# Fewer register loads in the expert loop, expert outputs added up by scattering DMAs, and expert weights split by GpSimd in 137 small pieces

## The chip, the cores and the metric

The kernel runs on one core of a Trainium2 chip. The metric is the device time of one execution in microseconds (us), lower is better. The kernel before takes 1826.67 us (median of three runs, 1822.92 to 1840.09). The profiled execution took 1827.34 us, of which 1825.6 us is the span that the trace shows.

## The reference, cut to what matters

Input x is 2048 tokens (4 blocks of 512) by 512 features, all float32.

```python
# first half: mamba fallback and MLP on the layer-normed x
h  = rmsnorm(x);  xp, z = split(h @ W_in.T)                 # 512 -> 2 x 1024
y  = silu(causal_conv4(xp) + conv_b) * silu(z);  x1 = x + y @ W_out.T
x2 = x1 + relu(rmsnorm(x1) @ W_mlp1.T) @ W_mlp2.T           # 512 -> 2048 -> 512
# second half: mixture of experts on layernorm(x2), added to x2
probs = softmax(f @ gate_w.T);  idx = top_k(probs + gate_b, 6) of 16 experts
for e in range(16):                                          # hidden width 352
    out_e = (silu(f @ w1[e].T + b1[e]) * (f @ w3[e].T + b3[e])) @ w2[e].T + b2[e]
    y += c[:, e] * out_e                                     # c is 0 where e is not chosen
z = shared expert of width 704, same form;   return x + y + z
```

Each token goes to 6 of 16 experts, 12,288 token-expert pairs in all. The kernel keeps float32 accuracy with float16 matmuls: every operand is split into a high and a low float16 part, and each product is three matmuls (high by high, high by low, low by high). Weights, which arrive in float32, have to be split the same way: multiply by 64, round to float16 (high), subtract (low).

## The kernel before, in words

**Units.** The dense work is 88 units. A unit is an up half (TensorE line 604, 24 matmuls into the PSUM tile `ring`) and a down half (line 615, 12 or 24 matmuls into `downs`). Units 0 to 31 are the mixer, 32 to 63 the MLP, 64 to 75 the first half of the shared expert, and 76 to 87, the second half of the shared expert, come last. `plan()` writes out by hand one list of steps that every engine walks in order, so a step that waits on an engine holds up all that stands behind it there. The down half of unit n stands ahead of the up half of unit n+2. At the end of a run of units of one token block, VectorE adds `downs` to `acc` (line 1349), and TensorE waits for that before the next run.

**Splitting of weights.** The weights of the dense units are split by ScalarE (high, line 820) and VectorE (low, line 1010). The 16 experts' weights and the shared expert's second half go the same way in 70 pieces (64 of 1088 columns, 6 of 768), during units 32 to 62: SyncE loads a piece to `staged` (line 423), ScalarE and VectorE write its parts to `moe`, SyncE stores them in DRAM as `e_split` (line 435). The steps "low" and "turn" store the normed rows (`f_rows`) and transpose them; "G", "P" and "places" are gate, ranks and the place of every token-expert pair in a table in DRAM. GpSimd writes this table with 96 indirect DMAs (line 551).

**Slots.** Between unit 75 and unit 76 come 111 slots of 128 token-expert pairs, each of one expert. For slot s GpSimd copies a column of the table (line 565) and gathers the 128 rows (line 568); ScalarE's queue transposes them (line 843); TensorE does 24 matmuls up (line 691) and, two slots later, 9 down (line 705); VectorE adds biases and multiplies (lines 1249, 1254, 1258, 1263), ScalarE applies silu and rounds (lines 848, 855), its queue transposes the hidden rows (line 868). VectorE scales the output (line 1271) to `rows`, and ScalarE's queue stores it in `y_rows` (line 860). Where slot s is found is read from a table in SBUF, `slot_row`, with `value_load`: TensorE reads two entries (the buffer that holds the expert's weights, and how many loads must have landed) ahead of each up half and again ahead of each down half. Weights of the experts go through three buffers that SyncE fills (lines 470 and 477).

**Tail.** After the slots, 96 gathers of 128 rows (line 591) bring the outputs back token by token, six per token, and VectorE adds each with its weight to `acc` (line 1293). These steps stand between the last 12 units. The last block is then added and stored.

## Time and profile before

| part of the span | us | TensorE busy | VectorE busy | ScalarE busy | GpSimd busy |
|---|---|---|---|---|---|
| 200 to 300 (mixer) | 100 | 96.91 | 70.31 | 52.65 | 0 |
| 400 to 500 (MLP, pieces) | 100 | 91.32 | 50.98 | 35.90 | 0 |
| 650 to 700 (end of MLP, gate) | 50 | 28.07 | 22.33 | 13.18 | 26.64 |
| 1400 to 1600 (slots) | 200 | 169.64 | 80.74 | 29.30 | 35.34 |
| 1700 to 1826 (tail) | 126 | 76.51 | 74.56 | 11.62 | 75.21 |

The profiled execution took 1827.34 us, its span is 1825.6 us. Over the span TensorE is busy 1494.8 us (82%), VectorE 906.9 (50%), ScalarE 464.6 (25%), GpSimd 336.0 (18%), at a mean granted clock of 0.944. The table is to be read by stage: TensorE is nearly full in the mixer and the slots and about 60% busy in the tail. "Idle before, releaser" in the rows below is the time in which the engine did nothing before an instruction, and what ended it; "issue" means that the profile shows nothing that it waited for.

### The profile page before, as it was taken

What the parts mean: (1) busy time and instruction counts of PE and PEld (TensorE: products, weight loads), DVE (VectorE), ACT (ScalarE), POOL (GpSimd) and SP (SyncE); (2) the same over time, 40 slices, a digit from 0 to 9 for tenths busy, and PEclk for the clock granted to TensorE, in tenths of its full rate; (3) what the DMA queues carried; (4) which work ended last, traced back from release to release, by engine and by line L of the source; (5) the groups of instructions that cost most, each with busy time, mean ns of one, the idle gap of its engine ahead of it and who ended that gap; (6) DMA issues with size and microseconds to landing.
All of it is one profiled execution on the core that took longest, in us unless ns stands there. A gap on an engine that the chain in (4) does not pass through costs nothing.

```text
span 1825.6 us, 27334 instructions
## 1 busy us (share of the span) xinstructions
PE 1494.8 (82%) x7579; PEld 735.1 (40%) x7580; DVE 906.9 (50%) x1691; ACT 464.6 (25%) x665; POOL 336.0 (18%) x430
## 2 busy tenths in 40 slices
PE   4789999989998759788788887886888888888873
PEld 2334444443343324333444443443444444444331
DVE  6766677555545546466343343432343344345565
ACT  4654455333324333321111111110111111111110
POOL 0000000000000051464111111110111211114665
PEclk9899999999999879898899999997999999999987
DMA  4211000578775864223867669999858756556557
GB/s 146 74 41 47 24 24 25 180 244 288 241 243 195 252 156 136 64 47 129 218 150 187 155 153 254 260 211 229 212 147 216 185 144 148 139 146 168 159 162 230
DMA packets 312422, 293.47 MB, mean 161 GB/s; under 512 B 236276, under 2 KB 237812, under 8 KB 311336
## 3 DMA queue, kind: packets, MB, share of 16 engines
q1 hardware_dynamic: 53736, 153.81, 25.6%
q10 hardware_dynamic: 238896, 84.25, 21.9%
q0 software_dynamic: 19728, 54.59, 11.2%
q8 instruction: 37, 0.61, 0.1%
q14 instruction: 25, 0.20, 0.0%
HBM read 161.79 MB, written 75.68 MB: 130 GB/s over the span
## 4 chain that ended last, share of the span: by engine, by line
PE 44%; DVE 19%; DMA 16%; issue 9%; ACT 7%; ACTq 2%; POOL 1%; SPq 1%; POOLq 0%; DVEq 0%
PE ring L691 20%; PE downs L705 11%; PE ring L604 8%; PE downs L615 5%; DMA staged<-w_moe 5%; DMA moe<-rows 3%; DMA rows<-y_rows,out_i 3%; DVE tmp L1055 3%; DVE moe L1010 2%; DVE acc L1349 2%; ACTq L909 2%; DMA rows<-f_rows,tokens_now 2%; DVE weights L1010 2%; POOL rows L591 1%; ACT moe L820 1%
## 5 line engine op out<-in xcount | busy, mean ns | idle before, releaser
L691 PE MATMUL ring<-weights,moe 128*128 x2664 | 425.5, 317 | 122.3 <-issue 108.5
L604 PE MATMUL ring<-xt,weights 128*128 128x512 f16 x2048 | 477.9, 386 | 15.6 <-DVE h L1062 9.2
L615 PE MATMUL downs<-weights,hidden 128*128 128x512 f16 x1408 | 351.8, 401 | 86.9 <-DVE acc L1349 54.8
L691 PEld LDWEIGHTS ring<-weights,moe 128*128 128x128 f16 x2664 | 257.9, 99 | 304.3 <-issue 173.9
L604 PEld LDWEIGHTS ring<-xt,weights 128*128 128x128 f16 x2048 | 202.4, 99 | 264.9 <-issue 18.2
L705 PE MATMUL downs<-weights,hidden 128*128 x999 | 239.4, 386 | 20.3 <-DMA weights<-e_split 8.7
L615 PEld LDWEIGHTS downs<-weights,hidden 128*128 128x128 f16 x1408 | 142.0, 102 | 277.0 <-issue 91.2
L551 POOL DMA_INDIRECT token_at<-token_no,table_i x96 | 101.4, 1057 | 739.4 <-DVE table_i L1163 711.4
L1249 DVE SCALAR_TENSOR_TENSOR sil<-ring,staged 128x352 f32<-128x352 f32 x111 | 58.2, 524 | 220.1 <-PE ring L691 210.6
L848 ACT ACTIVATE sil<-sil 128x352 f32<-128x352 f32 x111 | 55.1, 497 | 437.0 <-DVE sil L1249 404.6
L705 PEld LDWEIGHTS downs<-weights,hidden 128*128 128x128 f16 x999 | 98.0, 99 | 137.7 <-issue 53.5
L1010 DVE SCALAR_TENSOR_TENSOR moe<-staged,moe 128x1088 f16<-128x1088 f32 (+1 forms) x70 | 87.2, 1260 | 100.2 <-ACT moe L820 100.1
L568 POOL DMA_INDIRECT rows<-f_rows,tokens_now x111 | 110.0, 991 | 90.2 <-POOL tokens_now L565 87.1
L565 POOL COPY tokens_now<-tokens 128x1 int32 x111 | 20.2, 182 | 570.7 <-DMA moe<-rows 566.0
L1254 DVE SCALAR_TENSOR_TENSOR h<-ring,staged 128x352 f32<-128x352 f32 x111 | 58.1, 524 | 129.7 <-PE ring L691 129.7
L1263 DVE TENSOR_TENSOR xpad<-h,xpad 128x352 f16<-128x352 f32 x111 | 58.3, 525 | 122.6 <-ACT xpad L855 122.6
L855 ACT ACTIVATE xpad<-h 128x352 f16<-128x352 f32 x111 | 55.1, 497 | 251.1 <-DVE h L1258 184.0
L591 POOL DMA_INDIRECT rows<-y_rows,out_i x96 | 101.3, 1055 | 72.6 <-DVE acc L1293 38.4
L820 ACT ACTIVATE moe<-staged 128x1088 f16<-128x1088 f32 (+1 forms) x70 | 75.2, 1084 | 147.1 <-DMA staged<-w_moe 131.9
L1293 DVE SCALAR_TENSOR_TENSOR acc<-rows,weight_k,acc 128x512 f32<-128x512 f32 x96 | 69.3, 748 | 48.9 <-DMA rows<-y_rows,out_i 48.6
L1055 DVE SCALAR_TENSOR_TENSOR tmp<-xpad,convp,tmp 128x512 f32<-128x512 f32 x96 | 72.1, 751 | 28.7 <-ACT tmp L931 26.3
L1334 DVE SCALAR_TENSOR_TENSOR hidden<-ring,hidden 128x1024 f16<-128x1024 f32 x32 | 39.1, 1221 | 82.7 <-ACT hidden L946 82.6
(172 smaller groups left out, 897.2 us busy)
## 6 DMA issues: line engine op xcount, KB each, us to landing
staged<-w_moe SPq DMA_DIRECT2D x64, 544.0 KB, 5.1
e_split<-moe SPq DMA_DIRECT2D x64, 544.0 KB, 3.5
y_rows<-rows ACTq DMA_DIRECT2D x111, 256.0 KB, 2.3
weights<-e_split SPq DMA_DIRECT2D x16, 1408.0 KB, 8.7
weights<-e_split SPq DMA_DIRECT2D x16, 768.0 KB
rows<-x SPq DMA_DIRECT2D x8, 1024.0 KB, 5.3
staged<-w_mlp SPq DMA_DIRECT2D x8, 1024.0 KB, 5.4
staged<-w_mix SPq DMA_DIRECT2D x8, 768.0 KB, 4.3
```

Source lines behind the costliest of these rows:

```text
L551: pool.indirect_dma_start(token_at, bass.IndirectOffsetOnAxis(ap=table_i[:, b, t, k:k + 1].bitcast(U32), axis=0), token_no[:, b * NT + t:b ...
L568: pool.indirect_dma_start(xrow[:, par, :], None, f_rows, bass.IndirectOffsetOnAxis(ap=tokens_now[:, par:par + 1].bitcast(U32), axis=0)).th ...
L591: pool.indirect_dma_start(got(n), None, y_rows[0:FIRST_SLOTS[k] * SLOT, :], bass.IndirectOffsetOnAxis(ap=out_i[:, b, t, k:k + 1].bitcast(U ...
L604: mm = pe.matmul(ring[:, 2 * slot + m, :], w_of(pw, w0, P), rows_t(px, k), start=(k == 0 and n == 0), stop=(k == KD - 1 and n == 2))
L615: mm = pe.matmul(downs[:, t, :], hidden[:, hslot, ph, c, t * P:(t + 1) * P], w_of(pw, UP + c * D, D), start=(first and c == 0 and n == 0), ...
L691: mm = pe.matmul(ring[:, i % 2 * 2 + m, 0:HE], xs[:, i % RING, px * KD + k, :], expert(j, (2 * k + m) * HE, HE, pw), start=(k == 0 and n = ...
L705: mm = pe.matmul(downs[:, i % 2, :], hid[i % RING][:, ph * 3 + c, :], expert(j, EUP + c * D, D, pw), start=(c == 0 and n == 0), stop=(c == ...
L820: act.activation(dst, staged[:, i % 2, 0:cols], ACT.Copy, scale=WS).then_inc(w_high, 1)
L1010: dve.scalar_tensor_tensor(out=low, in0=staged[:, i % 2, 0:cols], scalar=WS, in1=high, op0=ALU.mult, op1=ALU.subtract).then_inc(w_ready, 1)
L1055: ins = dve.scalar_tensor_tensor(out=tmp[:, u % 2, :], in0=xpad[:, u % 2, tap:tap + TB], scalar=convp[:, cc, tap:tap + 1], in1=tmp[:, u % ...
L1263: dve.tensor_tensor(hrow[:, i % 2, HP:HP + HE], un, hrow[:, i % 2, 0:HE], ALU.subtract).then_inc(r_hid, 1)
L1293: dve.scalar_tensor_tensor(out=acc[:, b, t, :], in0=got(n), scalar=weight_k[:, b, t, k:k + 1], in1=acc[:, b, t, :], op0=ALU.mult, op1=ALU. ...
```

## The change

The same result, by the same matmuls, with four differences.

1. **Register loads.** TensorE loads the buffer number of slot s+1 once, behind the up half of slot s, and keeps it in one of four registers; the second table entry is read by GpSimd alone, in `weights_here`, which waits for the expert's three loads and raises two semaphores, `up_here` and `down_here`, on which TensorE and VectorE wait.
2. **Adding scatters.** VectorE multiplies the output of a slot with the token's weight, which now stands in the table beside the token's number. GpSimd scatters the 128 rows with an adding DMA to `sums_at`, two DRAM arrays (even and odd slots) that SyncE fills with zeros at unit 36. The order in GpSimd's loop is gather(s), weights_here(s-1), scatter(s-7); a scatter waits for the one two slots before. In the tail the 96 gathers and adds are gone: SyncE loads both sums of a block (1 MB each) and VectorE adds them, once per block (step "S").
3. **Pieces.** ScalarE and VectorE no longer split the experts' weights. GpSimd does it alone, with three instructions a piece, in 137 pieces (128 of 544 columns and 9 of 512); SyncE loads and stores them, two per unit from unit 3 on and 79 over units 32 to 60. SyncE waits for a piece to be done before it stores it and loads the next but one.
4. GpSimd does all pieces before it writes the first row of the places table. VectorE picks the weights ahead of the places.

```diff
-PARTS = 4
+PARTS = 8
+LAG = 7
+PAIRS = 12
+MIX_PIECES = 58
...
-        after[at[MLP, 0, 0, 0] + p * 31 // N_PIECES].append(("split", N_STAGED + p))
+        late = p - MIX_PIECES
+        after[3 + p // 2 if late < 0 else at[MLP, 0, 0, 0] + late * 29 // (N_PIECES - MIX_PIECES)].append(("piece", p))
...
+            def pass_piece(p):
+                if p == 0:
+                    load_piece(0)
+                else:
+                    sp.wait_ge(piece_done, p)
+                    store_piece(p - 1)
+                if p + 1 < N_PIECES:
+                    load_piece(p + 1)
...
+            def clear_sums():
+                sp.wait_ge(zeros_set, 1)
+                for dst in sums_at:
+                    sp.dma_start(dst[0:T, :].rearrange("(t p h) d -> t p (h d)", p=P, h=2).rearrange("t p n -> p t n"),
+                                 zeros.unsqueeze(1).to_broadcast([P, T // P // 2, 2 * D])).then_inc(zeroed, 16)
...
+            for p in range(N_PIECES):
+                cols = piece_cols(p)
+                pool.wait_ge(piece_loaded[p % 2], 16 * (p // 2 + 1))
+                if p >= 2:
+                    pool.wait_ge(split_stored[p % 2], 16 * (p // 2))
+                source = piece_in[:, p % 2, 0:cols]
+                pool.tensor_scalar(source, source, WS, None, ALU.mult).then_inc(piece_scaled, 1)
+                pool.wait_ge(piece_scaled, p + 1)
+                pool.tensor_copy(piece[:, p % 2, 0, 0:cols], source).then_inc(piece_high, 1)
+                pool.wait_ge(piece_high, p + 1)
+                pool.tensor_tensor(piece[:, p % 2, 1, 0:cols], source, piece[:, p % 2, 0, 0:cols], ALU.subtract
+                                   ).then_inc(piece_done, 1)
...
+            def weights_here(s):
+                loads = pool.value_load(slot_row[0:1, bass.ds(s * TABLE + 1, 1)], min_val=1, max_val=E)
+                pool.wait_ge(e_loaded, loads * 16)
+                pool.wait_ge(b_loaded, loads * 16)
+                pool.sem_inc(up_here, 1)
+                pool.wait_ge(d_loaded, loads * 16)
+                pool.sem_inc(down_here, 1)
+
+            def scatter(s, i, free):
+                pool.wait_ge(r_y, s + 1)
+                if free is not None:
+                    pool.wait_ge(y_stored[i % 2], free)
+                pool.sem_inc(scattering, 1)
+                pool.indirect_dma_start(
+                    sums_at[i % 2], bass.IndirectOffsetOnAxis(ap=pair_now[:, i % PAIRS, 0:1].bitcast(U32), axis=0),
+                    yout[:, i % 2, :], None, compute_op=ALU.add).then_inc(y_stored[i % 2], 16)
...
+                for i in range(FIRST, FIRST + PAIRS):
+                    gather(t * PAIRS + i, i, t * (PAIRS * 16 // RING) + turned(i - 2)[1])
+                    weights_here(t * PAIRS + (i - 1))
+                    scatter(t * PAIRS + (i - LAG), i - LAG, t * (PAIRS * 8) + 16 * ((i - LAG) // 2))
...
-            for n in range(NB * NT * TOP):
...
-                pool.indirect_dma_start(
-                    got(n), None, y_rows[0:FIRST_SLOTS[k] * SLOT, :],
...
             def slot_up(s, i, x_landed, free):
-                j, loads = slot_buffer(s), slot_loads(s)
-                pe.wait_ge(e_loaded, loads * 16)
+                j = buffer_of(i)
+                pe.wait_ge(up_here, s + 1)
...
-                dve.tensor_scalar(yout[:, i % 2, :], downs[:, i % 2, :], 1 / WS, None, ALU.mult).then_inc(r_y, 1)
+                dve.wait_ge(pair_ready, s + 1)
+                dve.tensor_scalar(yout[:, i % 2, :], downs[:, i % 2, :], pair_now[:, i % PAIRS, 1:2].bitcast(F32), 1 / WS,
+                                  ALU.mult, ALU.mult).then_inc(r_y, 1)
```

**TensorE between a down half and an up half of two slots.** TENSOR_LOAD is the read of an entry of `slot_row`, ISA are register operations and waits. Before:

```order
L705 MATMUL downs<-weights,hidden 128x512 x2
L675 ISA
L675 TENSOR_LOAD slot_row
L675 ISA x2
L679 ISA
L679 TENSOR_LOAD slot_row
L679 ISA x2
L684 REGISTER_ALU
L691 ISA
```

With the change, from the end of an up half over the start of the down half, and then from a down half to the next up half:

```order
L763 MATMUL ring<-weights,moe 128x352 x2
L747 ISA
L747 TENSOR_LOAD slot_row
L777 ISA
L777 MATMUL downs<-weights,hidden 128x512
...
L777 MATMUL downs<-weights,hidden 128x512 x2
L751 ISA
L763 ISA
L763 MATMUL ring<-weights,moe 128x352
```

Two loads stood between a down half and an up half, and two more ahead of the down half; now one stands ahead of the down half and none ahead of the up half.

**GpSimd in its slot loop.** One slot before:

```order
L562 ISA
L562 TENSOR_LOAD slot_row
L562 ISA x2
L565 ISA
L565 COPY tokens_now<-tokens 128x1
L566 REGISTER_ALU
L568 DMA rows<-f_rows,tokens_now 128x1024
```

One slot with the change:

```order
L612 TENSOR_LOAD slot_row
L612 ISA x2
L615 ISA
L615 COPY pair_now<-rows 128x2
L617 REGISTER_ALU
L619 DMA rows<-f_rows,pair_now 128x1024
L626 ISA
L626 TENSOR_LOAD slot_row
L626 ISA x2
L627 REGISTER_ALU
L637 REGISTER_ALU
L639 DMA sums_at<-rows,pair_now 2176x512
```

A second table read, with the waits for the weights, and the scatter now stand behind every gather.

**ScalarE at the first MLP units.** Before:

```order
L916 ACTIVATE xt<-ring 128x1024
L946 ACTIVATE hidden<-ring 128x1024
L820 ACTIVATE moe<-staged 128x1088 x3
L916 ACTIVATE xt<-ring 128x1024
L946 ACTIVATE hidden<-ring 128x1024
```

With the change:

```order
L981 ACTIVATE xt<-ring 128x1024
L1011 ACTIVATE hidden<-ring 128x1024
L981 ACTIVATE xt<-ring 128x1024
L1011 ACTIVATE hidden<-ring 128x1024
```

The splitting of pieces has left ScalarE's list, and VectorE's in the same way.

## Rows read from the trace of the kernel before

**Rows 1.** Windows: stretch, its length, busy us of each engine, clock, DMA share, GB/s.
```profile
200.00:300.00 100.00, 96.91 (x464) 45.53 (x462) 70.31 (x105) 52.65 (x73) 0.00 (x0) 1.00 0.10 33
...
1700.00:1826.00 126.00, 76.51 (x326) 32.64 (x323) 74.56 (x107) 11.62 (x18) 75.21 (x72) 0.82 0.63 186
```

**Rows 2.** Timeline of TensorE, slots in the quiet stretch: start, busy, idle before.
```profile
1443.37 3.75 PE L691 MATMUL ring<-weights,moe 128*128 x24 [1.15 <-issue]
...
1653.71 3.75 PE L691 MATMUL ring<-weights,moe 128*128 x24 [0.80 <-issue]
```

**Rows 3.** Groups by line and shape, TensorE, 1440 to 1653.71: busy, mean ns, idle.
```profile
L691 PE MATMUL ring<-weights,moe 128*128 x745 | 116.6, 313 | 31.3 <-issue 31.3
```

**Rows 4.** Instructions of line 679: duration in ns (min/median/max), first and last start.
```profile
L679 PEldq TENSOR_LOAD <-slot_row x222: 294/309/967, 869.5 to 1674.7; - x111
```

**Rows 5.** Timeline of all engines, one slot in the quiet stretch.
```profile
1449.60 0.69 DVE L1271 TENSOR_SCALAR rows<-downs 128x512 f32<-128x512 f32 x1
...
1452.68 0.53 DVE L1249 SCALAR_TENSOR_TENSOR sil<-ring,staged 128x352 f32<-128x352 f32 x1 [2.39 <-PE ring L691]
...
1453.47 1.25 ACTq L843 DMA_TRANSPOSE moe<-rows  x1
...
1456.68 0.18 POOL L565 COPY tokens_now<-tokens 128x1 int32 x1 [4.76 <-DMA moe<-rows]
...
1457.66 0.98 POOL L568 DMA_INDIRECT rows<-f_rows,tokens_now  x1 [0.79 <-POOL tokens_now L565]
```

**Rows 6.** DMA, 1010 to 1080: queue shares; issues with median us to landing.
```profile
q10 hardware_dynamic: 21200, 7.74, 46.9%
q0 software_dynamic: 850, 2.76, 14.4%
...
y_rows<-rows ACTq DMA_DIRECT2D x11, 256.0 KB, 2.2
...
rows<-f_rows,tokens_now POOLq DMA_INDIRECT x10, 3.4
```

**Rows 7.** Timeline of TensorE, first and last slot start of the disturbed stretch.
```profile
1101.23 3.75 PE L691 MATMUL ring<-weights,moe 128*128 x24 [0.97 <-issue]
...
1300.28 5.43 PE L691 MATMUL ring<-weights,moe 128*128 x24 [2.88 <-issue]
```

**Rows 8.** Groups by line and shape, 330 to 600; last, from the page, DMA issues.
```profile
L615 PE MATMUL downs<-weights,hidden 128*128 128x512 f16 x550 | 128.1, 391 | 18.6 <-DVE acc L1349 15.7 <-DVE hidden L1334 2.9
...
L1010 DVE SCALAR_TENSOR_TENSOR moe<-staged,moe 128x1088 f16<-128x1088 f32 x49 | 62.7, 1289 | 76.7 <-ACT moe L820 76.7
...
staged<-w_moe SPq DMA_DIRECT2D x64, 544.0 KB, 5.1
```

**Rows 9.** Timeline of TensorE at the two first gate steps.
```profile
612.62 1.43 PE L742 MATMUL ring<-gate,xt 128*128 128x16 f16 x48 [11.96 <-issue]
...
684.32 1.43 PE L742 MATMUL ring<-gate,xt 128*128 128x16 f16 x48 [12.71 <-DVE hidden L1334]
```

**Rows 10.** Groups by line and shape, GpSimd, whole span.
```profile
L551 POOL DMA_INDIRECT token_at<-token_no,table_i x96 | 101.4, 1057 | 739.4 <-DVE table_i L1163 711.4 <-issue 28.1
...
L542 POOL MEMSET tokens<- 128x256 int32 x1 | 0.3, 301 | 0.0
L533 POOL TENSOR_SCALAR_AFFINE_SELECT before<-ones 128x128 f16<-128x128 f16 x1 | 0.3, 292 | 0.1
```

**Rows 11.** Timeline of TensorE, up half of unit 3.
```profile
59.42 8.08 PE L604 MATMUL ring<-xt,weights 128*128 128x512 f16 x24 [3.81 <-DVE h L1062]
```

**Rows 12.** Groups by line and shape, VectorE in the mixer, 60 to 330.
```profile
L1055 DVE SCALAR_TENSOR_TENSOR tmp<-xpad,convp,tmp 128x512 f32<-128x512 f32 x87 | 65.3, 751 | 22.9 <-ACT tmp L931 20.7
```

**Rows 13.** Timeline of GpSimd, the last write of the places table.
```profile
843.53 1.11 POOL L551 DMA_INDIRECT token_at<-token_no,table_i  x1 [0.30 <-issue]
```

**Rows 14.** Timeline of TensorE and VectorE: last slot's up half, last addition of the kernel.
```profile
1660.11 3.75 PE L691 MATMUL ring<-weights,moe 128*128 x24 [0.52 <-issue]
...
1820.44 2.48 DVE L1349 SCALAR_TENSOR_TENSOR acc<-downs,acc 128x512 f32<-128x512 f32 x4
```

More of the change, by code:

```diff
@@ L110, in plan @@
         after[last + 6].append(("places", b))
-        after[at[MLP, 1, NB - 1, 3] + 8 + b].append(("rows", b))
     after[at[MLP, 1, NB - 1, 3] + 7].append(("slots",))
@@ L127, in plan @@
     steps += down(ahead - 2) + down(ahead - 1)
-    tail = [("Y", N_SLOTS - 3), ("U", ahead), ("RD", N_SLOTS - 2), ("Y", N_SLOTS - 2), "adds", ("U", ahead + 1),
-            ("RD", N_SLOTS - 1), ("Y", N_SLOTS - 1), "adds"]
+    tail = [("Y", N_SLOTS - 3), ("U", ahead), ("RD", N_SLOTS - 2), ("Y", N_SLOTS - 2), ("U", ahead + 1),
+            ("RD", N_SLOTS - 1), ("Y", N_SLOTS - 1)]
     for n in range(ahead + 2, len(units)):
-        tail += down(n - 2) + [("U", n), "adds"]
-    tail += down(len(units) - 2) + ["adds"] + down(len(units) - 1)
-    places = [i for i, step in enumerate(tail) if step == "adds"]
-    first, total = sum(EARLY_ADDS), TOP * T // P
-    for n, i in reversed(list(enumerate(places))):
-        tail[i:i + 1] = [("C", m) for m in range(first + TAIL_ADDS * n, min(first + TAIL_ADDS * (n + 1), total))]
-    assert first + TAIL_ADDS * len(places) >= total
+        tail += down(n - 2) + [("U", n)]
+        if n >= ahead + 4 and n % 2 == 0:
+            tail.append(("S", (n - ahead - 4) // 2))
+    tail += down(len(units) - 2) + down(len(units) - 1)
+    assert [s[1] for s in tail if s[0] == "S"] == list(range(NB))
     return units, ahead, steps, tail
@@ L573, in _, with one_scatter @@
+            def one_scatter(s):
+                scatter(s, s, 16 * (s // 2) if s >= 2 else None)
             pool.wait_ge(stored, 16 * NB)
             pool.wait_ge(f_turned, 16 * NT * NB)
+            pool.wait_ge(zeroed, 16 * 5)
             for s in range(FIRST):
-                gather(s, s % 2, turned(s - 2) if s >= 2 else None)
-            with pool.Fori(0, LOOPED // RING) as t:
-                for i in range(FIRST, FIRST + RING):
-                    which, least = turned(i - 2)
-                    gather(t * RING + i, i % 2, (which, t * 16 + least))
@@ L1004, in split_low @@
                 dve.wait_ge(w_high, i + 1)
[L1005 to L1009 removed]
+                buf, c0 = split_place(w)
+                high, low = (weights[:, buf, p, c0:c0 + cols] for p in range(2))
                 dve.scalar_tensor_tensor(out=low, in0=staged[:, i % 2, 0:cols], scalar=WS, in1=high, op0=ALU.mult,
```

290 lines of the change are left out of this document (141 added, 149 removed).

## The prediction, made before the changed kernel ran

> **What bounds the kernel now.** I read the windows by stage first, then TensorE's timeline in the slots, then the idle times before its groups. TensorE bounds mixer, MLP and slots; what matters is what ends its idle time. In the quiet slots one up half follows the other every (1653.71 - 1443.37) / 31 = 6.79 us [rows 2], and 31.3 us of idle lie ahead of the 31 up halves, 1.01 us a slot, all "issue" [rows 3]: no wait ends it, and what stands there in TensorE's list are two table reads of 0.31 us with their register work [rows 4]. Between 1101.23 and 1300.28, where experts with few slots follow each other and their weights must be loaded, 24 slots take 199 us, 8.29 each [rows 7]. In the tail TensorE is busy 76.51 of 126 us [rows 1]: it waits for VectorE's adds, which wait for the gathers. In the MLP its idle time is ended by VectorE: 18.6 us ahead of line 615 [rows 8]. At the first two gate steps it stands still for 11.96 and 12.71 us [rows 9].
>
> **The change part by part.** *Tail.* 96 gathers and 96 adds go; four pairs of 1 MB loads and eight adds come, and they can run while TensorE does units 76 to 87. Idle there is 126 - 76.51 = 49.5 us [rows 1]; the last add begins at 1820.44 [rows 14] of a span of 1825.6, so about 5 us of closing add and store remain, and something like 4 us at the step from the last slot to the units. Gain: some 40 us of idle, and 8 us because the granted clock of 0.82 in this window [rows 1] should stay near full when the stalls are gone. **-48** (bounds -55 and -35).
>
> *Table reads.* TensorE's floor is 6.79 - 1.01 = 5.78 us a slot [rows 2, 3], as the one read left stands ahead of a down half. For 87 slots outside the disturbed stretch that would be -88 us, if nothing else were late next. **Late next is the scatter.** Before VectorE can write the output of slot s, the scatter of slot s-2 must have landed; GpSimd issues it behind the gather of s+5, and that gather waits for the transpose of the rows of s+3, which ScalarE's queue issues once VectorE has done line 1249 of slot s+1. Round this ring, two slots: output 0.69, line 1249 0.53 [rows 5]; 0.26 to the transpose's issue (1453.47 less 1453.21) and 1456.68 - 1453.47 = 3.21 to GpSimd's copy; 1457.66 - 1456.68 + 0.98 = 1.96 to the end of the gather's issue [rows 5]; then the new table read of 0.3 [rows 4] with its waits and semaphores, and the scatter's own set-up, for which I put 1.1. That is 7.75, say 7.9 with semaphores, plus the scatter's landing time L. No row shows an adding DMA. From below, the plain store of the same 256 KB lands after 2.2 us; the gather of 128 rows after 3.4 [rows 6]. An adding one reads its rows of DRAM and then writes them, so from above I bound it by a store and two gathers, 2.2 + 2 * 3.4 = 9.0. I take 4.65, nearest the gather: that time and one gather's transfer more (14.4% of 70 us for 10 gathers is 1.0 us each [rows 6]), with something for the write. Period (7.9 + 4.65) / 2 = 6.28 us, so 87 * (6.28 - 6.79) = **-44** (at L = 3.4 TensorE's floor holds, -88; at 6.5 the period is 7.2, +36; at 9.0 it is 8.45, +144).
>
> *The disturbed stretch.* Its DMA work grows by about 1.3 us a slot (the adding scatter for the store), and `weights_here` makes GpSimd wait for the weights of slot s about three slots before TensorE needs them; the gathers and scatters behind that wait stand still. Four or five of the short experts' loads come later than that, each some 5 to 10 us. **+30** over these 24 slots (bounds 0 and +60).
>
> As to the add itself, the Trainium skill (Collectives: The Full Stack, "The bandwidth ceiling") says that a reducing transfer is slower not for the addition but because it reads two sources, at a measured ratio of 1.93 to a copy. No row here shows it; taken on the whole landing of a gather it would put the period at (7.9 + 3.4 * 1.93) / 2 = 7.2 us and the whole time near 1817, which is the second rival below.
>
> *MLP.* VectorE is rid of 49 low parts of 1.29 us and their 76.7 us of waiting in order [rows 8], ScalarE of the high parts. The adds that TensorE waits for then come at once: of 18.6 us of idle I take **-15** (bounds -25, with the clock that the stalls cost, and 0). *Gate steps.* The 12 and 13 us [rows 9] are ahead of transposes that ScalarE issued late behind pieces, and that crawled beside piece traffic; I take **-18** of 24.7 (bounds -35 and +10).
>
> *Pieces on GpSimd.* Nothing else is to do there till the places come. Three instructions a piece; by the memset (0.301 us for 256 elements) an instruction on 544 costs 0.64 us, by the select (0.292 for 128) 1.24 [rows 10], so a piece 1.9 to 3.7 us; I take 2.9. A load of 544 KB lands after 5.1 us [rows 8], one of half the size perhaps after 3.7 (2.2 for the 256 KB of [rows 6] from below); with 1.1 for SyncE's two issues it alternates with GpSimd's work over two buffers: (3.7 + 1.1 + 2.9) / 2 = 3.9 us a piece. At 128.1 / 550 = 0.233 us a matmul [rows 8] a mixer unit of 36 takes 8.4 us and an MLP unit of 48 takes 11.2, so the plan asks for a piece every 4.2 and every 4.1 us. SyncE keeps step, barely. The 8.9 MB of zeros hold it up once, for 80 us at the rate of that load, perhaps 30 with the queue full; the first thing that this can hurt is the loads of x for the MLP and the store of `f_rows` behind piece 118. Cost on the path: nothing, covered by some 100 us of slack ahead of the last table writes (below). The Trainium skill (GPSIMD Engine Reference, "Elementwise") gives 1.8 cycles an element for one input and 2.6 for two at 1.2 GHz; by that estimate a piece takes 2.8 us.
>
> *Mixer.* VectorE has 70 of 100 us to do there [rows 1] and TensorE little idle; pieces beside it cost **+5** (bounds 0 and +31). Weights picked first delay the places by 2.5 us, hidden by the units up to 75.
>
> Sum: -48 - 44 + 30 - 15 - 18 + 5 = -90 us on 1827.3, which is the profiled execution and stands 0.7 us over the median: **1737 us**.
>
> **The rivals.** (1) *Forecast*, 0.50: 1700 to 1775.
> (2) *The scatter is the bound of the slots*: L of 6.5 us, 7.2 us a slot, 1827 - 48 + 36 + 30 - 33 + 5 = 1817. For it: the transposes hold 46.9% and the gathers 14.4% of the DMA engines already [rows 6]. Against: landings in quiet slots are short. 0.16, a quarter of it above 1845.
> (3) *The scatter is cheap*, TensorE's floor holds and the disturbed stretch costs 10: 1827 - 48 - 88 + 10 - 33 + 5 = 1673. 0.16.
> (4) *Slower, by GpSimd's pace.* All 137 pieces stand ahead of the 96 table writes, which cost 1.057 + 0.3 each at most, 122 us by the usual 1.27, and the last ended at 844.6 [rows 10, 13]. Pieces begin near 60 us [rows 11], so they must end by 844.6 - 122 = 722, at 4.8 us a piece. Each 0.1 us more moves the first slot by 13.7 us. At 6.0 us they end at 882, +160, and the whole comes to 1827 + 160 - 62 = 1925. From 5.4 us a piece it is slower than before. For it: the bound of 3.7 us a piece with slow loads comes near; against: half-size pieces give short loads. 0.07.
> (5) *VectorE is slowed in the mixer.* Five of its instructions a unit take both operands from SBUF, each about 0.7 us (three at 751 ns [rows 12]), 3.6 us of the 5.9 that it works in a unit of 8.4 us (70.31 of 100 [rows 1]). If each met a GpSimd instruction of its own length, 9.5 us of work would stand in those 8.4, +31 over 28 units instead of the 5 in the sum: 1737 + 26 = 1763. The Trainium skill (SBUF — State Buffer, "Who interferes with whom") has that rule: a VectorE instruction with two SBUF inputs contends with a GpSimd one that reads SBUF. No row shows both at once, for GpSimd is idle in the mixer [rows 1]. 0.11.
>
> **How the numbers follow.** About 1% (18 us) is what a measurement can tell from no change. Faster by more: cases 1, 3 and 5 and a third of 2, 0.83. Within 1%: 0.07, from 2. Slower: 4 and the top of 2, 0.10. The range, 1660 to 1812, holds cases 1, 3, 5 and the lower half of 2, some 0.83 in all.
>
> **What would show it.** In the new profile: the period of up halves in the quiet slots (6.3; 5.8 for rival 3; 7.2 or more for 2), with idle ahead of VectorE's output step ended by `sums_at`; the scatter's landing (4.65); no "issue" idle of 1 us ahead of the up halves; a tail of about 115 us from the last up half (1660.11 now, to the end) with TensorE idle under 12; the pieces' end before 722 us; VectorE's taps still at 751 ns. I am wrong if the first slot starts after 871 us, or if the slots take as long as before.

## The result: slower by 3%, and where the profile puts it

The changed kernel takes 1890.0 us (median of 4 runs, 1876.5 to 1895.7) against 1830.0 for the kernel before: ratio 1.031, 95% interval 1.024 to 1.039. The forecast of 1737 was wrong in sign. Ratios here and below compare only executions in the faster of the two states that a kernel's runs fall into, each time with the kernel before as it ran alongside, and medians are of all executions. The profiled execution took 1876.5 us with a span of 1874.8, at a mean granted clock of 0.923 (0.944 before).

Marks on TensorE's timeline cut both profiled executions into stages; slots are counted by VectorE's first instruction of a slot.

| stage, us | before | after | difference | in my sum |
|---|---|---|---|---|
| start to the first product of an MLP unit (unit 32) | 337.8 | 374.2 | +36 | +5 |
| on to unit 56 | 276.1 | 236.1 | -40 | -15 |
| on to slot 0's up half (gate steps, table) | 257.8 | 245.8 | -12 | -18 |
| slots outside 32 to 56 | 592.8 | 632.8 | +40 | -44 |
| slots 32 to 56 | 195.6 | 278.6 | +83 | +30 |
| last up half to the end | 165.5 | 107.4 | -58 | -48 |

The tail and the MLP gave more than I asked of them. The slots lost 123 us where the sum said -14.

Windows of the changed kernel (columns as in [rows 1]):
```profile
200.00:300.00 100.00, 87.59 (x396) 39.33 (x395) 77.88 (x91) 39.88 (x58) 89.28 (x66) 0.95 0.45 139
...
500.00:600.00 100.00, 100.00 (x466) 45.31 (x464) 30.29 (x33) 18.83 (x21) 90.11 (x74) 1.00 0.52 150
...
1110.00:1300.00 190.00, 106.75 (x548) 58.35 (x547) 43.98 (x80) 15.90 (x32) 47.29 (x51) 0.76 0.93 154
...
1780.00:1874.00 94.00, 90.44 (x419) 40.59 (x416) 45.48 (x49) 14.49 (x22) 3.10 (x2) 1.00 0.43 140
```
The mixer (first row) has TensorE at 87.59 where it was at 96.91 [rows 1], with VectorE at 77.88 instead of 70.31 and GpSimd now busy. The MLP is full. In slots 32 to 56 TensorE works 106.75 of 190 us at a clock of 0.76; in the kernel before, over the same stretch, it is 141.65 at 0.92:
```profile
1110.00:1300.00 190.00, 141.65 (x747) 74.52 (x744) 61.53 (x113) 22.34 (x45) 25.27 (x42) 0.92 1.01 240
```
The tail is nearly full, at full clock.

Two groups of the page, columns as in [rows 3]: VectorE's output step and GpSimd's scatter.
```profile
L1314 DVE TENSOR_SCALAR rows<-downs,pair_now 128x512 f32<-128x512 f32 x111 | 83.2, 750 | 377.8 <-DMA sums_at<-rows,pair_now 373.5
...
L639 POOL DMA_INDIRECT sums_at<-rows,pair_now x111 | 179.4, 1617 | 115.8 <-issue 76.4
```
The output step now waits 373.5 us in all for an earlier scatter to land. That is the ring which the forecast named. The timeline shows one turn of it (start, busy, instruction, idle before it):
```profile
1641.58 0.19 POOL L615 COPY pair_now<-rows 128x2 int32 x1 [4.68 <-DMA moe<-rows]
...
1642.55 1.00 POOL L619 DMA_INDIRECT rows<-f_rows,pair_now  x1 [0.79 <-POOL pair_now L615]
...
1644.20 1.85 POOL L639 DMA_INDIRECT sums_at<-rows,pair_now  x1 [0.64 <-issue]
...
1649.78 0.75 DVE L1314 TENSOR_SCALAR rows<-downs,pair_now 128x512 f32<-128x512 f32 x1 [5.19 <-DMA sums_at<-rows,pair_now]
...
1650.80 0.53 DVE L1291 SCALAR_TENSOR_TENSOR sil<-ring,staged 128x352 f32<-128x352 f32 x1 [0.27 <-issue]
...
1651.58 1.52 ACTq L915 DMA_TRANSPOSE moe<-rows  x1
...
1655.64 0.18 POOL L615 COPY pair_now<-rows 128x2 int32 x1 [4.35 <-DMA moe<-rows]
```
From copy to copy it takes 1655.64 - 1641.58 = 14.06 us for two slots: 2.62 from the copy to the scatter's issue, 5.58 to its landing, 1.02 to VectorE's gate step of the next slot, 0.78 to the transpose's issue, 4.06 to the next copy. So 7.03 us a slot, where TensorE's own work is under 6.

DMA of the changed kernel, 1500 to 1640 (columns as in [rows 6]):
```profile
q0 software_dynamic: 4383, 10.19, 40.4%
q10 hardware_dynamic: 34516, 8.54, 34.0%
...
rows<-f_rows,pair_now POOLq DMA_INDIRECT x19, 3.5
sums_at<-rows,pair_now POOLq DMA_INDIRECT x19, 5.4
```
The adding scatter lands after 5.4 us, the gather after 3.5 as before [rows 6]. GpSimd's queue holds 40.4% of the engines where it held 14.4% [rows 6] (13.7% between 1500 and 1640 of the kernel before); the store of `y_rows` has left q10, which falls from 46.9% (45.6% between 1500 and 1640) to 34.0%.

### The profile page after: what moved, and what is told of

Same layout as the page of the kernel before. It is cut to its first block, busy times and chain, and to the rows that moved or that the text cites. A ratio compares the mean times of both kernels' runs of the same rounds, so it can differ in the third digit from the quotient of the medians.

```text
span 1874.8 us, 26342 instructions
## 1 busy us (share of the span) xinstructions
PE 1503.6 (80%) x7579; PEld 749.2 (40%) x7580; DVE 835.8 (45%) x1504; ACT 391.7 (21%) x595; POOL 936.1 (50%) x857
## 4 chain that ended last, share of the span: by engine, by line
DMA 36%; PE 19%; DVE 15%; POOL 9%; issue 9%; ACT 4%; POOLq 2%; SPq 2%; ACTq 2%; DVEq 2%
DMA moe<-rows 15%; DMA sums_at<-rows,pair_now 13%; PE ring L674 8%; DMA moe<-w_moe 6%; PE ring L763 5%; PE downs L685 4%; POOL moe L588 4%; POOL moe L592 3%; DVE tmp L1115 3%; PE downs L777 2%; POOL moe L590 2%; DVE sil L1291 1%; DVEq L1286 1%; DVE weights L1070 1%; ACTq L974 1%
## 5 line engine op out<-in xcount | busy, mean ns | idle before, releaser
L763 PE MATMUL ring<-weights,moe 128*128 x2664 | 455.9, 332 | 224.8 <-issue 141.4
L588 POOL TENSOR_SCALAR moe<-moe 128x544 f32<-128x544 f32 (+1 forms) x137 | 237.6, 1734 | 165.0 <-DMA moe<-w_moe 162.1
L1314 DVE TENSOR_SCALAR rows<-downs,pair_now 128x512 f32<-128x512 f32 x111 | 83.2, 750 | 377.8 <-DMA sums_at<-rows,pair_now 373.5
L615 POOL COPY pair_now<-rows 128x2 int32 x111 | 33.0, 297 | 427.1 <-DMA moe<-rows 422.6
L639 POOL DMA_INDIRECT sums_at<-rows,pair_now x111 | 179.4, 1617 | 115.8 <-issue 76.4
L592 POOL TENSOR_TENSOR moe<-moe 128x544 f16<-128x544 f32 (+1 forms) x137 | 189.4, 1383 | 11.7
L619 POOL DMA_INDIRECT rows<-f_rows,pair_now x111 | 113.3, 1021 | 91.3 <-POOL pair_now L615 85.2
L599 POOL DMA_INDIRECT place_at<-pair_i,table_i x96 | 95.3, 993 | 29.1 <-issue 29.1
L590 POOL CAST moe<-moe 128x544 f16<-128x544 f32 (+1 forms) x137 | 98.6, 719 | 9.3
L1011 ACT ACTIVATE hidden<-ring 128x1024 f16<-128x1024 f32 x32 | 32.7, 1021 | 226.9 <-PE ring L674 186.2
## 6 DMA issues: line engine op xcount, KB each, us to landing
sums_at<-xpad SPq DMA_DIRECT2D x2, 4096.0 KB, 17.7
```

The source lines that it names most:

```text
L588: pool.tensor_scalar(source, source, WS, None, ALU.mult).then_inc(piece_scaled, 1)
L590: pool.tensor_copy(piece[:, p % 2, 0, 0:cols], source).then_inc(piece_high, 1)
L592: pool.tensor_tensor(piece[:, p % 2, 1, 0:cols], source, piece[:, p % 2, 0, 0:cols], ALU.subtract).then_inc(piece_done, 1)
L599: pool.indirect_dma_start(place_at, bass.IndirectOffsetOnAxis(ap=table_i[:, b, t, k:k + 1].bitcast(U32), axis=0), pair_i[:, b, t, k, :], N ...
L619: pool.indirect_dma_start(xrow[:, i % 2, :], None, f_rows, bass.IndirectOffsetOnAxis(ap=pair_now[:, i % PAIRS, 0:1].bitcast(U32), axis=0)) ...
L639: pool.indirect_dma_start(sums_at[i % 2], bass.IndirectOffsetOnAxis(ap=pair_now[:, i % PAIRS, 0:1].bitcast(U32), axis=0), yout[:, i % 2, : ...
```

## Experiments

Theory A: the order on GpSimd (gather, wait for weights, scatter) and only two output buffers close the ring above. Rival B: the adding scatter's traffic fills the DMA engines. Rival C: GpSimd's wait for the weights (`weights_here`) holds it up. For the mixer: GpSimd's passes lengthen VectorE's instructions, or piece traffic does. The slots of each profiled execution, counted as in the table above (the expectations count by matmul records, which gives some 5 us less; "MB" is what is changed against the kernel before, the rest against the changed kernel):

| kernel | median us | ratio to before, 95% | slot 0 at | slots 32 to 56 | other slots |
|---|---|---|---|---|---|
| before | 1830 | | 871.7 | 195.6 | 592.8 |
| changed kernel | 1890.0 | 1.024 to 1.039 | 856.0 | 278.6 | 632.8 |
| e1 scatter first | 1739.5 | 0.938 to 0.952 | 854.6 | 251.0 | 530.3 |
| e2 plain scatter | 1787.3 | | 851.9 | 245.8 | 599.6 |
| e4 8 columns in the mixer | 1831.2 | 0.981 to 0.996 | 818.4 | 303.5 | 632.2 |
| e6 four buffers | 1715.1 | 0.934 to 0.946 | 853.9 | 217.1 | 556.7 |
| e7 = e1 + e6 | 1718.7 | 0.929 to 0.945 | 853.9 | 190.8 | 564.8 |
| e9 = e1 + loads in four | 1715.7 | 0.936 to 0.950 | 852.0 | 195.7 | 535.3 |
| e10 = e1 + e6 + loads in four | 1716.5 | 0.937 to 0.948 | 854.4 | 204.5 | 546.6 |
| e11 = e10, 40 pieces in the mixer | 1773.7 | 0.970 to 0.980 | 915.8 | 215.5 | 527.6 |
| e12 = e7, plain scatter | 1663.9 | 0.904 to 0.920 | 856.1 | 197.2 | 505.8 |
| e13 = e7, table reads back | 1795.9 | 0.976 to 0.991 | 857.5 | 204.9 | 636.3 |
| b1 = before + table loads | 1731.8 | 0.945 to 0.954 | 871.8 | 174.0 | 504.4 |
| b2 = b1 + pieces | 1701.3 | 0.918 to 0.935 | 840.8 | 193.6 | 512.2 |
| b4 = b1 + idle adds | 1812.9 | 0.976 to 0.998 | 868.5 | 244.7 | 556.3 |
| b5 = b2 + loads in four | 1697.3 | 0.926 to 0.941 | 837.1 | 173.7 | 521.7 |

Executions of one kernel differ by some 2% here (e1: 1717.9 to 1758.5), so a stage of one profile is read to about 10 us. Nor is the profiled execution always near the median: it took 1745.0 us for e1, 1692.0 for e9, 1806.4 for e2, 1863.2 for e4, 1835.6 for b4, 1715.8 for b1. Where two such profiles are compared, the medians are given beside the stages. e2, e4 and e12 leave out a part of the work (the sums, or the split of pieces), so their times are for the argument only.

**e1, scatter first.**
```diff
-                    gather(t * PAIRS + i, i, ...)
-                    weights_here(t * PAIRS + (i - 1))
                     scatter(t * PAIRS + (i - LAG), i - LAG, ...)
+                    gather(t * PAIRS + i, i, ...)
+                    weights_here(t * PAIRS + (i - 1))
```


> In GpSimd's loop of the changed kernel the adding scatter of slot s-7 is issued ahead of the gather of slot s (and of the wait for weights) instead of behind them; nothing else moves. Theory A (the order on GpSimd closes a ring: gather of s waits for the transposes of rows s-2, the scatter stands behind it, and VectorE's output step stands behind the scatter's landing): the scatter no longer waits for a transpose of x, the 110 slot periods fall from 911 us to 720 to 800 us, the whole kernel to 1690 to 1780 us. Rival B (the 16 DMA engines are the limit, by the adding scatter's own traffic): the same transfers are still made, 911 us plus or minus 15, 1875 to 1905 us. Rival C (the wait for the expert's weights on GpSimd holds everything): a few us less at most, since that wait still stands ahead of the next scatter: 1860 to 1895 us.

1739.5 us. Three lines in another order give back 150 us: A holds, C falls (the wait stands ahead of the next scatter still). VectorE's wait for `sums_at` falls from 373.5 to 83.0 us. But slots 32 to 56 keep 55 us more than before (251.0 to 195.6), which A had not asked for.

**e6, four buffers**, in the change's own order.
```diff
-        yout = rows[:, 0, 2:4]
+        youts = [rows[:, i // 2, 2 + i % 2] for i in range(4)]
...
-                slot_sums(s, s, 16 * (s // 2) if s >= 2 else None)
+                slot_sums(s, s, 16 * (s // 2) - 16 if s >= 4 else None)
```


> The changed kernel with its own order on GpSimd (gather of s, wait for weights, scatter of s-7) and four buffers for the output rows instead of two, so that VectorE's output step waits for the landing of scatter s-4. If the order costs its 150 us through that wait alone (ring of gather, transpose, scatter, output step), twice the buffers give most of it back: slots from 911 to 750 to 790 us, the kernel to 1715 to 1770 us. If the order costs through GpSimd itself (the gather comes late because the scatter ahead of it was late), the buffers help little: slots above 850 us, the kernel above 1820 us.

1715.1 us, at the good end: twice the buffers open the same ring, the order left as it was. So neither the order nor the landing was the fault alone; together they were a closed ring of two slots.

**e2, plain scatter.** The argument `compute_op=ALU.add` of the scatter is gone.

> The changed kernel with the scatter of output rows writing instead of adding: the same descriptors and bytes, the sums are not formed (the last writer of a row wins), so the output lacks the other experts' parts. If the add is what makes the scatter's landing long (4.5 to 5.0 us in the quiet stretch against 3.2 for the gather), landing falls to 3 to 3.5 us, and by theory A, where a ring of two slots is 9.0 us plus the landing, two quiet slots fall from 14.0 to about 12.5 us: 911 to about 830 us, 1800 to 1820 us in all. If the landing is the same, nothing changes: 1875 to 1905 us.

1787.3 us, a little under the range; its scatter lands after 3.6 us between 1500 and 1640 where the adding one took 5.4 (1.5 times). It shows what the landing is worth in the closed ring.

**b1, the table loads alone.** The kernel before with `load_buffer` and `buffer_of` on TensorE, `weights_here` on GpSimd and the wait for `up_here` on VectorE, as in the diff of the change.

> The kernel before with one part of the change alone: TensorE takes the buffer number from a register that was loaded one slot ahead, and the counts of landed weights are passed on by GpSimd (up_here, down_here), as in the changed kernel; rows of y still go out by ScalarE's queue and are gathered at the end, pieces are split by ScalarE and VectorE. My sum priced this part at the quiet slots' gain, 110 slots by about 0.5 us, 44 us: 1785 us. If another ring binds the slots of before (the transposes of x and of hidden through ScalarE and SyncE), it is 1815 to 1835 us. If GpSimd's wait for weights is what costs the changed kernel its time, it is already slower here: 1850 us or more.

1731.8 us, beyond all that I expected: -95 us, and C falls again. (The part holds both sides of the change of register loads: fewer reads on TensorE and the waits on GpSimd; no run parts them, but e13 takes both back.) 60 us of quiet slots, windows of b1 and, below, of e1:
```profile
1440.00:1500.00 60.00, 60.00 (x361) 35.16 (x360) 29.67 (x55) 10.42 (x21) 12.79 (x22) 1.00 0.75 177
```
```profile
1440.00:1500.00 60.00, 58.98 (x352) 34.18 (x350) 29.36 (x53) 10.53 (x22) 29.73 (x32) 1.00 1.03 170
```
TensorE never stops in b1; its up halves follow each other every 5.52 us. The slots outside 32 to 56 fall by 592.8 - 504.4 = 88 us: the number that the forecast gave "if nothing else were late next". In the changed kernel the ring takes it all.

**b4, idle adds.**
```diff
+            def extra_scatter(s, i, n):
+                ...
+                pool.indirect_dma_start(spill[i % 2], <rows 128 * (i % 4) on>, <fixed data>, None,
+                                        compute_op=ALU.add).then_inc(extra[i % 2], 16)
```


> The kernel before with the table loads alone (b1, 1731.8 us, 673 us from slot 0 to slot 110) and one more transfer a slot: an adding scatter of 256 KB from fixed data into a tensor that nobody reads, issued by GpSimd right behind the gather; only the next such scatter of its parity waits for it. The stores of y_rows and the gathers at the end stay. In the scatter-first kernel (e1) the slots still take 776 us, nearly all of the 103 us above b1 in slots 32 to 56 (10.3, 8.4 and 11.9 us a slot against 7.1, 6.1 and 7.7). Theory B2 (the DMA engines are full there: the adding scatter's traffic itself lengthens the stretch): slots 32 to 56 grow from 167 us to 220 to 260 us, the kernel to 1790 to 1830 us. Theory A2 (only what waits for the scatter's landing matters): 167 grows to 190 at most, the kernel to 1735 to 1755 us.

1812.9 us, inside B2's range. Nobody but the next such scatter may wait for these, yet slots 32 to 56 grow by 71 us and the others by 52. GpSimd itself waits for none of them to land; an issue costs it 1.6 us, but it stands idle 351.5 us for transposed rows. So a second, hidden ring is not the reason, and traffic costs by itself. The 123 us are too high, though: they set b4's profile of 1835.6 against b1's of 1715.8, while the medians differ by 81. And the kernel carries more traffic than the changed one, as the stores of `y_rows` are still there, so the changed kernel's scatters should cost less than 81 us by their traffic.

**e7 and e12: scatter first and four buffers; then the same without the add.** Edits as in e1, e6 and e2.

> The scatter-first kernel (e1, 1739.5 us) with four buffers for the output rows instead of two: VectorE's output step of slot s waits for the landing of scatter s-4, not s-2. Under A2 (the landing's wait makes the rest of the loss) the slots fall from 776 to 690 to 720 us, the kernel to 1655 to 1690 us; under B2 (traffic) they stay at 750 to 780 us, the kernel at 1710 to 1745 us.

> Scatter first and four buffers (e7, 1718.7 us), with the scatter writing instead of adding; the sums are not formed. Nobody is held by the landing here, so what is left is traffic: the adding scatter reads its rows of DRAM before it writes. If that half of its traffic fills the engines in slots 32 to 56, they fall from 190 (203 to 219 in sister kernels) to 165 to 175 us and the kernel to 1675 to 1695 us. If not, it stays within 1705 to 1725 us.

e7 takes 1718.7 us, in B2's range, though slots 32 to 56 did fall by 60 us from e1's profile (the medians fell by 21): both theories hold a part. e12 takes 1663.9, below the expected range, but the gain lies elsewhere than I had put it: slots 32 to 56 stay (190.8 and 197.2), the others fall from 564.8 to 505.8, which is b1's value. The DMA queues between 1440 and 1540 of e7, and below of e12:
```profile
q10 hardware_dynamic: 31370, 7.76, 54.0%
q0 software_dynamic: 3745, 8.79, 53.1%
```
```profile
q10 hardware_dynamic: 33889, 8.38, 47.0%
q0 software_dynamic: 2880, 9.44, 31.3%
```
With the add, packets take more than the whole time of the 16 engines; without it 78%, and TensorE runs at its 5.52 us a slot. VectorE waits for no scatter in e7, so this is what the add costs beyond the ring: 55 us between the medians, some 45 by the middles of the two ratio intervals (0.937 and 0.912). The fuller engines are its likeliest reason; the adding scatter also costs GpSimd 1.6 us to issue where the plain one costs 1.0, and no run parts the two. (e7's slots 70 to 87 took 143 us against 106 to 119 in its sisters, so its other slots are some 25 us too high in that execution.)

**e9, e10 and b5, the up half's load in four.**
```diff
-                sp.dma_start(halves[:, :, 0:EUP], split[:, :, 0:EUP]).then_inc(e_loaded, 16)
+                for c0 in range(0, EUP, EUP // 4):
+                    sp.dma_start(halves[:, :, c0:c0 + EUP // 4], split[:, :, c0:c0 + EUP // 4]).then_inc(e_loaded, 16)
```


> The scatter-first kernel (e1) with the 1408 KB load of an expert's up half issued as four loads of 704 columns each, so that its packets are a quarter as long. If the transposes of x rows (256-byte packets) land late because each stands behind long packets of that load, POOL's and TensorE's longest waits for them (19.8 us) fall to 8 to 12 us, slots 32 to 56 from 245 to 190 to 215 us, the kernel to 1685 to 1715 us. If the engines are simply full, 245 plus or minus 10, the kernel 1730 to 1750 us.

> Scatter first, four output buffers and the up half's load in four (e1, e7 and e9 together). Each of the two took slots 32 to 56 from 245 to 190 us in its profiled run. If they take away the same thing (slack against late landings), together 180 to 190 us and the kernel 1690 to 1715 us; if they add, 150 to 170 us and 1655 to 1685 us. Bound: those slots took 167 us without the adding scatter.

> The kernel before with the table loads and the pieces (b2, 1701.3 us) and the up half's load in four. b2's slots 32 to 56 took 187 us, b1's 167; with shorter packets ahead of the transposes 150 to 170 us, the kernel 1670 to 1695 us. If shorter packets only helped where the adding scatter fills the engines, 1695 to 1710 us. Beside e10 it tells what the adding scatters are worth in the best surroundings found here: their tail is 50 to 58 us shorter, their slots longer.

e9: 1715.7 us, slots 32 to 56 down to 195.7; GpSimd's longest wait for a transposed row is 18.0 us still (19.8 in e1) and the total 214.1 instead of 265.4. (The stage fell by 55 us but the median by 24; e9's profiled execution lies 24 under its median.) e10 is no better than either part: they take away the same thing. b5's slots 32 to 56 fell by 20 us, but its median of 1697.3 is within the spread of b2's 1701.3. So shorter packets help where late landings hold someone; that each transpose stands behind long packets is not shown, only likely. What it looks like in the changed kernel:
```profile
1144.46 1.48 ACTq L915 DMA_TRANSPOSE moe<-rows  x1
1144.80 0.54 SPq L494 DMA_DIRECT2D weights<-e_split  x1
...
1163.51 0.18 POOL L615 COPY pair_now<-rows 128x2 int32 x1 [19.37 <-DMA moe<-rows]
```
The transpose is issued 0.34 us ahead of a 1408 KB load and is there only 19 us later. In the kernel before:
```profile
1152.74 1.25 ACTq L843 DMA_TRANSPOSE moe<-rows  x1
1154.43 0.55 SPq L470 DMA_DIRECT2D weights<-e_split  x1
1156.85 0.18 POOL L565 COPY tokens_now<-tokens 128x1 int32 x1 [3.36 <-DMA moe<-rows]
```
There the lead is 1.7 us, and the row is transposed after 4.1. The lead went with the ring: VectorE's steps come back to back after its wait for the scatter, so the transpose and the load that they release start together. Counted over both traces, wherever GpSimd waited for the row: in the changed kernel eleven transposes issued 0.24 to 0.65 us ahead of a 1408 KB load were there after 6.4 to 19.2 us; in the kernel before five with a lead of 1.7 to 1.8 us were there after 3.2 to 4.1. But one there with a short lead was late too,
```profile
1119.07 2.33 ACTq L843 DMA_TRANSPOSE moe<-rows  x1
1119.43 0.54 SPq L470 DMA_DIRECT2D weights<-e_split  x1
...
1136.21 0.18 POOL L565 COPY tokens_now<-tokens 128x1 int32 x1 [12.14 <-DMA moe<-rows]
```
after 17.1 us, and so were others that were issued behind a load. Late rows beside loads were there before the adding scatters; a short lead goes with them, and that it is their cause is not shown.

**e13, table reads back.** e7 with TensorE and VectorE reading the table as before, no `weights_here`.

> Scatter first and four buffers (e7), with the table reads as in the kernel before: TensorE and VectorE read buffer and count for themselves ahead of each half, and GpSimd passes nothing on. In the kernel before, taking those reads away gave 95 us (b1). If they are worth the same beside the adding scatters, this kernel takes 1790 to 1820 us, and the adding scatters without the table reads would have been about as fast as the kernel before. If GpSimd's waits for weights had cost as much as the reads, it is 1700 to 1740 us.

1795.9 us: 77 us more than e7, so the table loads are worth nearly as much beside the scatters as in b1 (95), and the waits on GpSimd cost nothing that shows.

**b2, table loads and pieces.** The kernel before with b1's edit and all of the diff on `piece`.

> The kernel before with two parts of the change, the table loads (b1, 1731.8 us) and the pieces on GpSimd in half size from the fourth unit on, without the adding scatters. From the stages of the changed kernel: mixer +36, MLP -40, gate -12, so 1716 us (1705 to 1725). If the pieces had cost the slots something (they end at 713.7 us, ahead of slot 0), the slots would lie above b1's 673 us; I expect 665 to 680.

1701.3 us, 30 under b1 (15 expected). Its slots took 706 us, above b1's 678, most of it in 32 to 56, by two late transposed rows (GpSimd waits 19.1 and 14.2 us for them, in a kernel without adding scatters); b5, the same but for its loads, has 695. Of the kernels that leave nothing out, b2 and b5 are the fastest here: 7% under the kernel before, 10% under the changed one. Beside b5, e10 has a tail shorter by 57 us and slots longer by as much (751 to 695), and starts them 17 us later.

**e4, 8 columns in the mixer.**
```diff
+                width = 8 if p < MIX_PIECES else cols
```


> The changed kernel, but GpSimd works on 8 columns only of each of the first 58 pieces (those that stand beside the mixer); loads, stores and waits stay, and from piece 58 on all is as before. It leaves out the split of those pieces, so experts 0 to 7 get wrong weights; slots and routing have the same shape. The mixer of the changed kernel took 374.2 us up to the first half of the MLP's second product against 337.8 before. Theory (GpSimd's passes lengthen VectorE's two-input instructions): 374 falls to 335 to 345, the kernel by 30 to 38 us. Rival (the loads and stores of pieces, or the waits of SyncE's queue for them, delay the mixer): 370 to 376, the kernel the same within 5 us.

The first product of unit 32 comes at 334.85 us instead of 374.20: -39, slot 0 at 818.4 instead of 856.0. VectorE's taps between 60 and 330 (busy, mean ns, idle), in the changed kernel and below in e4, with the loads and stores of pieces the same in both:
```profile
L1115 DVE SCALAR_TENSOR_TENSOR tmp<-xpad,convp,tmp 128x512 f32<-128x512 f32 x78 | 77.5, 994 | 14.2 <-ACT tmp L996 12.2
```
```profile
L1120 DVE SCALAR_TENSOR_TENSOR tmp<-xpad,convp,tmp 128x512 f32<-128x512 f32 x87 | 65.4, 752 | 22.9 <-ACT tmp L1001 20.6
```
994 against 752 ns (751 before [rows 12]): GpSimd's passes are the cause, not the traffic. (The kernel's median fell by 59 us, more than these 38; its ten runs spread from 1791 to 1869 and the slots of its profile are longer, not shorter, so I take nothing from the rest.)

**e11, 40 pieces in the mixer.** `MIX_PIECES = 58` becomes 40 in e10.

> The kernel of e10 with 40 pieces beside the mixer instead of 58 (94 instead of 76 behind it). The mixer's loss of 36 to 39 us beside 58 pieces is 0.65 us a piece, so 18 fewer give 12 us back: first half of the MLP's second product at 362 instead of 374 us. The later pieces need 94 x 3.6 = 338 us and end at 700 to 715 us, ahead of the first table write. The kernel is 8 to 12 us faster than e10; if GpSimd is late there, slot 0 moves instead, and it is the same or slower.

The mixer gave what was asked: 359.08 instead of 374.20. But the kernel lost 57 us. ScalarE's step after the MLP and TensorE behind it, then GpSimd's first table write and TensorE's first slot:
```profile
677.01 2.93 ACT L879 ACTIVATE rows<-acc,small 128x512 f32<-128x512 f32 x4 [63.99 <-DMA f_rows<-rows]
```
```profile
685.05 6.81 PE L686 MATMUL downs<-weights,hidden 128*128 128x512 f16 x24 [60.51 <-DVE hidden L1380]
```
```profile
769.24 1.16 POOL L600 DMA_INDIRECT place_at<-pair_i,table_i  x1 [0.17 <-issue]
```
```profile
915.79 9.45 PE L764 MATMUL ring<-weights,moe 128*128 x48 [21.45 <-DMA moe<-rows]
```
I had watched GpSimd's end, and expected it at 700 to 715 us. Two things came late. SyncE's queue: the store of `f_rows` (issued 671.55) stood behind the pieces, each of which waits for GpSimd, and ScalarE waited 64 us for its landing; by that TensorE ended its units at 894 us instead of 854. And GpSimd itself: the pieces ended at 769 us (711 in e10), some 4.4 us each and not 3.6, the last table write began at 891.6 instead of 834.3, and TensorE stood idle for another 21.45 us ahead of slot 0.

## Why the prediction was wrong, point by point

The profiled execution lies 139.5 us above the forecast of 1737. By stage that is +84 in the slots outside 32 to 56, +53 in slots 32 to 56, +31 in the mixer and +6 at the gate steps, less 25 in the MLP and 10 in the tail. The step that failed is the period of the scatter's ring, which the forecast put below the present period of a slot and the chip above it, together with two terms taken too low, the disturbed stretch and the mixer.

*What bounds the kernel, table reads:* right. Without them the slots outside 32 to 56 fall by 88 us (b1), as [rows 2, 3] gave for TensorE's floor. That the number is the same is partly luck: in quiet slots the period fell to 5.52 us, below the floor of 5.78 that I had reckoned, and the slots beside loads gave less.

*Late next is the scatter:* right in mechanism, wrong in size, and the size decided the sign. My ring had 7.9 us and a landing of 4.65. Measured: landing 5.58 (+0.9); transpose 4.06 for 3.21 (+0.85; not by the adding scatter alone, as the median to landing between 1440 and 1540 of b1 is 4.2); output and gate step to the transpose's issue 1.80 for 1.48 (+0.3); copy to scatter 2.62 for 3.06 (-0.4), and 0.15 that I had added for semaphores. In all 14.06 for 12.55, half of which makes each slot dearer: 0.75 us, 65 us over 87 slots. The other 19 of the 84 us are slots beside loads: between the first and the last up half there are 86 periods outside 32 to 56, and they took 632.8 / 86 = 7.36 us on average against 7.03 in the quiet turn above. That is rival 2, to which I gave 0.16. The Trainium skill's ratio of 1.93 for a reducing transfer (Collectives: The Full Stack, "The bandwidth ceiling") was nearer in its consequence than my 4.65 (by it 7.2 us a slot, measured 7.03), but not in the landing itself: the measured ones stand as 5.4 to 3.6 (e2), 1.5. It was right to ask which wait is next; the error was to forecast a value 0.5 us below the present period out of five terms, each taken from a row in which the new transfer was missing.

*The disturbed stretch:* +30 forecast, bounds 0 and 60, measured +83. Both reasons that I gave were weak: the wait for weights costs GpSimd 13.4 us in all, and 1.3 us a slot of DMA work is a number from the quiet stretch. What the runs put in its place: the ring (278.6 to 190.8 with e7) and traffic (174.0 to 244.7 with b4's idle adds). e12 says that it is not the add's reading alone. What is left in e7 and e12 over b1 (17 and 23 us) I could not divide between the scatter's traffic, its landing and GpSimd's longer issues; it stays open.

*Pieces:* forecast to end before 722 us, and they ended at 713.6, 8 us short of the limit where I had claimed slack. The first began at 87.89, not near 60, and its passes took GpSimd 3.4 to 4.1 us, not 2.9. The zeros landed after 17.7 us, where I had put 30 to 80.
```profile
L588 POOL TENSOR_SCALAR moe<-moe 128x544 f32<-128x544 f32 x50 | 96.0, 1919 | 117.1 <-DMA moe<-w_moe 116.9
L592 POOL TENSOR_TENSOR moe<-moe 128x544 f16<-128x544 f32 x49 | 70.2, 1434 | 4.2
L590 POOL CAST moe<-moe 128x544 f16<-128x544 f32 x49 | 37.9, 774 | 3.3
```
These are GpSimd's groups in the mixer of the changed kernel; after it the first of the three takes 1570 ns alone, so both engines slow each other. "Cost on the path: nothing" was wrong by a stall of 12 us. The store of `f_rows`, which the forecast named as first to be hurt, stood behind the pieces in SyncE's queue, ScalarE waited 15 us for it, and TensorE for ScalarE; below, the same down half in the kernel before:
```profile
641.04 2.93 ACT L878 ACTIVATE rows<-acc,small 128x512 f32<-128x512 f32 x4 [15.25 <-DMA f_rows<-rows]
```
```profile
649.08 7.36 PE L685 MATMUL downs<-weights,hidden 128*128 128x512 f16 x24 [12.43 <-DVE hidden L1379]
```
```profile
645.15 5.35 PE L615 MATMUL downs<-weights,hidden 128*128 128x512 f16 x24 [0.94 <-DVE hidden L1334]
```
Rival 4 did not come true in the changed kernel, but e11 shows how near it was: with 18 more pieces behind the mixer both the store of `f_rows` and the table writes were late.

*Mixer:* +5 forecast, +36 measured. Rival 5's estimate was 31, and its mechanism is shown by e4. The Trainium skill's rule (SBUF — State Buffer, "Who interferes with whom") held; I had given it 0.11 for want of a row that shows both engines at once, when no row could have.

*MLP and gate steps:* -40 and -12 for -15 and -18. The windows of the MLP, before and, below, after:
```profile
340.00:613.00 273.00, 241.64 (x1105) 108.98 (x1104) 135.87 (x132) 94.45 (x91) 0.00 (x0) 0.95 0.73 243
```
```profile
375.00:610.00 235.00, 235.00 (x1132) 108.05 (x1130) 80.29 (x82) 43.56 (x43) 188.65 (x153) 1.00 0.62 197
```
31 us of idle are gone, ahead of all of TensorE's lines and not of line 615 alone, which I had counted, and the rest is the granted clock, 0.95 then and 1.00 now. At the gate steps the two stalls of 11.96 and 12.71 us [rows 9] are gone or small (0 and 3.00), as forecast, but the new one of 12.43 us shown above took half of it back.

*Tail:* -58 for -48. It begins at 1767.41 and TensorE works 90.44 of 94 us.

*Chances:* 0.10 for slower. Rivals 2 and 5 came true together, and the stretch passed its upper bound. Rival 5 alone (1763) was inside the range and rival 2 (1817) just above it; I treated them as if they excluded each other. Together, 1817 + 26 and a stretch of +60 instead of +30 would have given 1873, near the 1876.5 measured; that it comes so near is luck in part, as the MLP and the tail gave 35 us more than their terms. I had named two signs of being wrong: the first slot came before 871 us, as it should, and the slots took longer than before, as they should not.

## What to carry to other kernels

When a change takes a stall from the critical engine, write down the ring that is late next with its buffer count: at (fixed terms + landing) / buffers, one more pair of buffers or an earlier issue is cheap insurance, and here it was worth 150 us. Price a new transfer twice, by what waits for its landing and by the time it holds the DMA engines, and test the second with a copy that nobody waits for. Rivals that do not exclude each other must be added before a range is drawn.

## What the hardware showed that I had not expected

- An adding scatter of 128 rows of 2 KB lands after 5.4 us where the plain one takes 3.6, and costs GpSimd 1.62 us to issue, the plain one 0.99 (e2), the gather 1.02. Free of any ring the add still costs 45 to 55 us in 111 slots (e7, e12).
- The three passes of a piece (544 columns) take GpSimd 1.57, 0.64 and 1.22 us when little else runs (e11, from 692.99); beside VectorE's mixer 1.92, 0.77 and 1.43, and VectorE's two-input instructions rise by a third (752 to 994 ns).
- Transposes issued 0.24 to 0.65 us ahead of a 1408 KB load landed after 6.4 to 19.2 us (eleven in the changed kernel); five with 1.7 to 1.8 us of lead after 3.2 to 4.1 (kernel before).
